# Layer norms moved from VectorE to ScalarE, and TensorE kept on zeros, in a one-core decoder layer

## What was changed

The apply step of all 48 layer norms moves to ScalarE as `Identity` with `scale = rstd` and `bias = -mean * rstd`; GpSimd computes that bias column in one more operation after its power. TensorE multiplies zeros nine times before its first projection, and 51 more times in groups of one to five between the steps of the drain. The context load shares a semaphore with the load of `x`. The call lists of TensorE, ScalarE, GpSimd and VectorE are reordered; the lists are cut here to their starts and to the drain.

```diff
+WARM_UP = 9
...
+        warm = sb("warm", [P, 512], BF16)
...
+        nmr = [sb(f"nmr{i}", [P, TILES]) for i in range(3)]
...
@@ load_ctx
-                             ).then_inc(ld_ctx[k.t], 16)
+                             ).then_inc(ld_x[k.t], 16)
...
@@ TensorE
+            def warm_up(n):
+
+                for _ in range(n):
+                    mm(ps_c[:], warm[:, 0:P], warm[:], start=True, stop=True)
+
+            def keep_warm(n):
+
+                pe.wait_ge(v_blocks, 2 * TILES)
+                for _ in range(n):
+                    mm(ps_qkv[:], warm[:, 0:P], warm[:], start=True, stop=True)
+
+            pe.wait_ge(warm_cleared, 1)
+            warm_up(WARM_UP)
...
             project_q(T[0])
             project_kv(T[0])
             mask_scores(T[0])
+            turn_v(T[0])
             score(T[0], 0)
-            turn_v(T[0])
+            project_q(T[1])
             score(T[0], 1)
-            project_q(T[1])
+            project_kv(T[1])
+            turn_v(T[1])
             shift(T[0])
...
+            turn_xq(T[14])
+            keep_warm(3)
+            up(T[14], 0)
+            turn_hq(T[12])
             turn_y(T[15])
-            up(T[14], 0)
-            down(T[11])
+            keep_warm(1)
+            down(T[12])
+            keep_warm(3)
             up(T[14], 1)
+            keep_warm(5)
             turn_xq(T[15])
-            turn_hq(T[12])
+            turn_hq(T[13])
             up(T[15], 0)
-            down(T[12])
+            keep_warm(3)
             up(T[15], 1)
-            turn_hq(T[13])
             down(T[13])
+            keep_warm(5)
             turn_hq(T[14])
+            keep_warm(3)
             down(T[14])
+            keep_warm(3)
             turn_hq(T[15])
+            keep_warm(2)
             down(T[15])
...
@@ ScalarE
+            def layernorm(k, i):
+
+                act.wait_ge(nmr_done[i], k.t + 1)
+                fn(x_ln[i][k.t][:], x_ln[i][k.t][:], ACT.Identity, bias=nmr[i][:, k.t:k.t + 1],
+                   scale=rstd[i][:, k.t:k.t + 1]).then_inc(ln_done[i], 1)
...
@@ GpSimd
                 g.tensor_tensor(rstd[i][:, k.t:k.t + 1], var_eps[i][:, k.t:k.t + 1], minus_half[:], ALU.pow
                                 ).then_inc(rstd_done[i], 1)
+                pool.wait_ge(rstd_done[i], k.t + 1)
+                g.tensor_scalar(nmr[i][:, k.t:k.t + 1], mv[i][:, k.t, 0:1], rstd[i][:, k.t:k.t + 1], -1.0,
+                                ALU.mult, ALU.mult).then_inc(nmr_done[i], 1)
...
@@ VectorE
+            v.memset(warm[:], 0.0).then_inc(warm_cleared, 1)
...
-            def layernorm(k, i):
-
-                dve.wait_ge(rstd_done[i], k.t + 1)
-                v.tensor_scalar(x_ln[i][k.t][:], x_ln[i][k.t][:], mv[i][:, k.t, 0:1], rstd[i][:, k.t:k.t + 1],
-                                ALU.subtract, ALU.mult).then_inc(ln_done[i], 1)
...
+            constants()
+            wkv_tables()
             copy_q(T[0])
+            kv_to_dmajor(T[0])
             q_to_dmajor(T[0])
-            constants()
-            kv_to_dmajor(T[0])
+            copy_q(T[1])
             max_quads(T[0])
+            kv_to_dmajor(T[1])
             max_rows(T[0])
             max_low_part(T[0])
```

More of the change, by code:

```diff
@@ L244, in decoder_layer @@
         rstd_done = [sem(f"rstd_done{i}") for i in range(3)]
+        nmr_done = [sem(f"nmr_done{i}") for i in range(3)]
         x1_ready = sem("x1_ready")
@@ L697, in _ @@
+            turn_xq(T[5])
             score(T[9], 1)
[L698 to L702, removed]
             up(T[5], 0)
             turn_y(T[6])
+            turn_hq(T[3])
             turn_v(T[10])
+            weigh_v(T[8])
+            turn_k(T[7])
             shift(T[9])
-            turn_k(T[7])
+            up(T[5], 1)
+            down(T[3])
+            turn_attn(T[8])
             project_q(T[11])
+            project_out(T[8])
@@ L749, in _ @@
[L749 to L752, removed]
+            up(T[8], 0)
+            turn_v(T[13])
+            turn_y(T[9])
             weigh_v(T[11])
-            turn_y(T[9])
-            up(T[8], 0)
+            down(T[5])
+            turn_k(T[10])
+            up(T[8], 1)
+            project_q(T[14])
             turn_hq(T[6])
             shift(T[12])
-            turn_k(T[10])
-            turn_v(T[13])
+            turn_attn(T[11])
@@ L773, in _ @@
+            turn_k(T[11])
+            score(T[13], 1)
+            up(T[9], 1)
+            turn_attn(T[12])
+            project_q(T[15])
+            project_out(T[12])
+            down(T[7])
             shift(T[13])
[L774 to L777, removed]
+            project_kv(T[15])
             mask_scores(T[14])
             score(T[14], 0)
-            turn_attn(T[12])
-            project_q(T[15])
-            score(T[14], 1)
@@ L796, in _ @@
+            up(T[11], 0)
+            weigh_v(T[14])
+            turn_v(T[15])
+            turn_y(T[12])
             mask_scores(T[15])
             score(T[15], 0)
+            turn_k(T[13])
+            up(T[11], 1)
             score(T[15], 1)
[L799 to L805, removed]
             turn_attn(T[14])
+            keep_warm(1)
+            project_out(T[14])
@@ L807, in _ @@
+            keep_warm(4)
             shift(T[15])
-            project_out(T[14])
-            up(T[11], 1)
+            turn_xq(T[12])
+            keep_warm(1)
+            up(T[12], 0)
+            turn_y(T[13])
+            weigh_v(T[15])
+            turn_k(T[14])
             turn_hq(T[9])
-            weigh_v(T[15])
-            turn_y(T[13])
-            turn_xq(T[12])
+            up(T[12], 1)
+            keep_warm(3)
             down(T[9])
-            turn_k(T[14])
-            up(T[12], 0)
+            keep_warm(1)
@@ L962, in _ @@
             now_from_past(T[0])
+            copy_v(T[3])
+            exp_scores(T[2], 1)
             exp_scores(T[2], 0)
-            exp_scores(T[2], 1)
-            copy_v(T[3])
+            round_weights(0)
+            layernorm(T[1], 0)
             exp_k(T[1])
+            layernorm(T[0], 1)
+            copy_v(T[4])
+            now_from_past(T[1])
+            round_weights(1)
+            copy_attn(T[2])
             exp_scores(T[3], 0)
             exp_scores(T[3], 1)
-            copy_attn(T[2])
@@ L970, in _ @@
[L970 to L973, removed]
+            scale_x(T[0])
             round_weights(2)
-            scale_x(T[0])
+            layernorm(T[2], 0)
+            copy_v(T[5])
+            layernorm(T[1], 1)
             exp_k(T[2])
+            copy_xq(T[0])
             copy_attn(T[3])
+            tanh_gate(T[0], 0)
+            copy_up(T[0], 0)
+            now_from_past(T[2])
             exp_scores(T[4], 1)
@@ L1014, in _ @@
-            scale_x(T[3])
+            layernorm(T[5], 0)
             copy_xq(T[3])
+            whole_h(T[1])
+            copy_v(T[8])
+            exp_k(T[5])
+            tanh_gate(T[3], 0)
             copy_up(T[3], 0)
-            scale_h(T[1])
-            copy_v(T[8])
-            tanh_gate(T[3], 0)
+            copy_attn(T[6])
+            now_from_past(T[5])
+            copy_hq(T[1])
             exp_scores(T[7], 1)
+            layernorm(T[4], 1)
+            tanh_gate(T[3], 1)
             exp_scores(T[7], 0)
-            whole_h(T[1])
@@ L1036, in _ @@
-            copy_v(T[9])
-            exp_k(T[6])
-            tanh_gate(T[4], 1)
-            copy_attn(T[7])
-            whole_h(T[2])
-            now_from_past(T[6])
+            layernorm(T[5], 1)
+            now_from_past(T[6])
+            copy_attn(T[7])
+            exp_scores(T[8], 1)
+            tanh_gate(T[4], 1)
+            exp_scores(T[8], 0)
+            scale_x(T[5])
+            copy_up(T[4], 1)
+            copy_hq(T[2])
             scale_h(T[3])
-            scale_x(T[5])
@@ L1087, in _ @@
+            scale_x(T[8])
             tanh_gate(T[7], 1)
-            scale_x(T[8])
+            copy_up(T[7], 1)
             scale_h(T[6])
+            copy_xq(T[8])
+            copy_hq(T[5])
+            tanh_gate(T[8], 0)
+            layernorm(T[10], 0)
             whole_h(T[6])
-            copy_xq(T[8])
-            copy_up(T[7], 1)
             copy_up(T[8], 0)
+            copy_v(T[13])
+            exp_k(T[10])
+            tanh_gate(T[8], 1)
+            layernorm(T[9], 1)
             copy_hq(T[6])
-            tanh_gate(T[8], 0)
@@ L1119, in _ @@
+            now_from_past(T[11])
+            copy_up(T[9], 1)
+            layernorm(T[10], 1)
+            scale_h(T[8])
+            exp_scores(T[13], 1)
+            exp_scores(T[13], 0)
             scale_x(T[10])
-            scale_h(T[8])
+            whole_h(T[8])
             copy_xq(T[10])
-            whole_h(T[8])
+            copy_hq(T[8])
             tanh_gate(T[10], 0)
+            copy_up(T[10], 0)
+            layernorm(T[12], 0)
+            layernorm(T[11], 1)
             exp_k(T[12])
+            copy_attn(T[13])
@@ L1148, in _ @@
+            layernorm(T[12], 1)
+            tanh_gate(T[11], 1)
```

(251 more changed lines are left out.)

1023 lines of the change are left out of this document (428 added, 595 removed).

## What the kernel has to compute

```python
def _layernorm(x, axis=-1, eps=1e-05):
    m = jnp.mean(x, axis=axis, keepdims=True)
    v = jnp.var(x, axis=axis, keepdims=True)
    return (x - m) / jnp.sqrt(v + eps)
...
# attention: per token, heads against heads (HD = 16)
q = apply_rope((x @ wq.T).reshape(b, s, H, HD), inv_freq)
k = apply_rope((x @ wk.T).reshape(b, s, H, HD), inv_freq)
v = (x @ wv.T).reshape(b, s, H, HD)
scores = jnp.einsum('bshd,bstd->bsht', q, k) / jnp.sqrt(jnp.float32(HD))
attn = jnp.einsum('bsht,bstd->bshd', jax.nn.softmax(scores, axis=-1), v)
...
# feed-forward: _activation_quant rounds to 8 bits per token, _weight_quant to -1, 0, 1
h = jax.nn.silu(_bitlinear(x, w1)) * _bitlinear(x, w2)
return _bitlinear(h, w3)
...
x = _layernorm(x + _L0_attn_ref(x, wq, wk, wv, wo, inv_freq))
x = _layernorm(x + _L0_xattn_ref(16, 128, 256, time_decay, time_first, x, ctx_2048))
x = _layernorm(x + _L0_ffn_ref(x, w1, w2, w3))
```

## The kernel as it stood

| | |
|---|---|
| time, median of 3 runs | 247.65 us (246.95 to 247.97) |
| the profiled execution | 247.96 us, span 246.0 us |
| TensorE (PE) busy | 205.2 us, 83% |
| VectorE (DVE) busy | 218.0 us, 89% |
| ScalarE (ACT) busy | 145.4 us, 59% |
| GpSimd (POOL) busy | 154.8 us, 63% |
| chain that ended last, by engine | DVE 54%, PE 16%, issue 15%, POOL 9% |

### One profiled run, no edit

The page is one execution under the profiler, slowest core; times in us unless marked ns, Lnnn a source line. Parts: engine busy times, 40 slices in busy tenths (PEclk is TensorE's granted clock), DMA queues, the critical chain, the costliest instruction groups (busy, mean ns, idle before and its releaser), DMA issues.

```text
span 246.0 us, 8397 instructions
## 1 busy us (share of the span) xinstructions
PE 205.2 (83%) x3298; PEld 138.2 (56%) x3298; DVE 218.0 (89%) x594; ACT 145.4 (59%) x304; POOL 154.8 (63%) x258
## 2 busy tenths in 40 slices
PE   2889999989689999999999999989888773666642
PEld 1266677657355667675776675757558552342331
DVE  2633689999999999999999999999999799989982
ACT  2315723666364758676777584759474768657750
POOL 5001036659787795677595759787668579798640
PEclk9979999999999999999999999999996899767555
DMA  6999820000000000000000000000000000101321
GB/s 203 385 334 343 238 69 3 4 0 3 3 1 3 4 3 3 3 3 0 5 3 3 4 3 0 4 3 3 0 4 3 3 1 0 44 3 43 129 85 43
DMA packets 11830, 12.22 MB, mean 50 GB/s; under 512 B 1736, under 2 KB 11016, under 8 KB 11792
## 3 DMA queue, kind: packets, MB, share of 16 engines
q1 hardware_dynamic: 11200, 11.67, 14.6%
q10 hardware_dynamic: 592, 0.03, 0.2%
HBM read 9.60 MB, written 2.10 MB: 48 GB/s over the span
## 4 chain that ended last, share of the span: by engine, by line
DVE 54%; PE 16%; issue 15%; POOL 9%; ACT 2%; DMA 2%; ACTq 1%; POOLq 0%; DVEq 0%
DVE x_res L1627 7%; DVE state L1637 5%; DVE stats L1613 5%; DVE gate L1663 4%; PE ps_qkv L420 4%; DVE quad_max L1573 3%; DVE amax_h L1669 3%; DVE den_rec L1642 3%; POOL rstd L1247 3%; DVE kvD L1567 3%; PE ps_o L491 3%; DVE o_tok L1590 2%; DVE qD L1562 2%; PE ps_s L456 2%; DMA u_bias<-first_in 2%
## 5 line engine op out<-in xcount | busy, mean ns | idle before, releaser
L1247 POOL TENSOR_TENSOR rstd<-var_eps,minus_half 128x1 f32<-128x1 f32 x48 | 29.2, 616 | 22.7 <-DVE var_eps L1621 22.5
L420 PE MATMUL ps_qkv<-wqkv,xT 128*128 128x512 f32 x64 | 32.8, 637 | 4.6 <-DVE q_tok L1551 4.6
L1262 POOL TENSOR_TENSOR hid<-gate,up_s 128x352 f32<-128x352 f32 x32 | 30.9, 969 | 4.3 <-issue 2.4
L1627 DVE TENSOR_SCALAR x_res<-x_res,mv,rstd 128x256 f32<-128x256 f32 x48 | 30.6, 647 | 3.2 <-POOL rstd L1247 3.1
L1253 POOL TENSOR_TENSOR attn<-o_tok,o_rec 128x256 f32<-128x256 f32 x16 | 10.0, 626 | 31.1 <-DVE o_rec L1595 31.1
L1218 POOL TENSOR_TENSOR frac<-state,now 128x512 f32<-128x512 f32 x16 | 19.1, 1192 | 15.6 <-DVE state L1637 13.6
L917 ACT ACTIVATE th<-ps_a,half_gate 128x352 f32<-128x352 f32 x32 | 17.6, 552 | 11.8 <-PE ps_b L546 11.4
L456 PE MATMUL ps_s<-qD,kvD 16*64 16x64 f32 x1024 | 22.6, 226 | 1.2 <-DVE kvD L1567 0.5
L414 PE MATMUL ps_qkv<-wqkv,xT 128*128 128x256 f32 x64 | 19.2, 426 | 5.3 <-DMA wqkv<-wqkv_in 4.7
L1637 DVE TENSOR_TENSOR_SCAN state<-w_tab,past 128x516 f32<-128x516 f32 x16 | 22.5, 1406 | 1.2 <-POOL past L1211 1.2
L456 PEld LDWEIGHTS ps_s<-qD,kvD 16*64 16x64 f32 x1024 | 18.3, 135 | 8.9 <-issue 7.6
(11 more groups left out here) (110 smaller groups left out, 544.5 us busy)
## 6 DMA issues: line engine op xcount, KB each, us to landing
xT<-xT_in SPq DMA_DIRECT2D x16, 128.0 KB, 5.5
x_res<-x_in SPq DMA_DIRECT2D x16, 128.0 KB, 5.4
ctxT<-ctxT_in SPq DMA_DIRECT2D x16, 128.0 KB, 5.3
out<-x_res SPq DMA_DIRECT2D x16, 128.0 KB, 1.7
w_raw<-w_in SPq DMA_DIRECT2D x2, 704.0 KB, 6.9
wqkv<-wqkv_in SPq DMA_DIRECT2D x2, 384.0 KB, 3.8
w_raw<-w_in SPq DMA_DIRECT2D x1, 640.0 KB, 8.1
wo<-wo_in SPq DMA_DIRECT2D x1, 256.0 KB, 4.5
```

The lines of the kernel that those rows point to most:

```text
L420: last = mm(ps_qkv[:], xT[k.t][:, h, :], wqkv[:, h, C:3 * C], start=h == 0, stop=h == 1)
L1247: g.tensor_tensor(rstd[i][:, k.t:k.t + 1], var_eps[i][:, k.t:k.t + 1], minus_half[:], ALU.pow).then_inc(rstd_done[i], 1)
L1262: g.tensor_tensor(hid[k.slot][:, cols], gate[k.slot][:, cols], up_s[k.slot][:, cols], ALU.mult).then_inc(hid_done[half], 1)
L1627: v.tensor_scalar(x_ln[i][k.t][:], x_ln[i][k.t][:], mv[i][:, k.t, 0:1], rstd[i][:, k.t:k.t + 1], ALU.subtract, ALU.mult).then_inc(ln_done[ ...
```

## On the chip

New time over old: 0.961, so faster.

The changed kernel took 237.69 us (median of 4, 236.82 to 239.46) against 247.81 us before: a ratio of 0.961 with a 95% interval of 0.954 to 0.967. The profiled execution took 239.46 us, its span 237.6 us, against 246.0 us before. It is the longest of the four; the other three took 1.5 to 2.6 us less, at a mean granted clock of 0.963 to 0.972 against its 0.956.

What follows compares the result with a forecast made beforehand. VectorE was taken to set the pace in the middle, with TensorE close behind, and to be fullest in the drain. Sum: 247.65 - 8 (middle) - 8 (drain) - 2 (start) + 0.3 = about 230 us, range 221 to 240.

Steps and rivals of the forecast that it cites:

- Middle, 8 us forecast: From 25 to 185 us: norms leave VectorE, TensorE becomes fullest; at most about 11 us to win, 8 us counted.
- The other side, priced at 256 us: Longer norm chains and queued norms stall strictly ordered TensorE at most of 48 norms: about 256 us; slower had chance 0.07.
- Drain, 8 us forecast: From 185 to 246 us: VectorE falls to 39.5 us, dependent chains decide; 8 us won, partly from a higher clock.
- Start, 2 us of gain forecast: First 25 us: a higher clock, worth at most 1.8 us, together with the new order gains 2 us.
- The bound itself: Start: the granted clock of 0.93 over 25 us is worth at most 1.8 us.
- What the move adds: 48 ScalarE passes at about 0.51 us and 48 GpSimd operations at about 0.45 us, on engines with room.
- The last norm's chain: End of the kernel: each norm's chain grows by about 0.3 us, and the last one pays it in full.

## Looking back

### Why the prediction held, and where its sum was wrong

The forecast was 230 us, between 221 and 240; the time was 237.7 us, against 247.8 us before. Three stretches are told apart below: the start, up to tile 2's key and value projection; the middle, from there to the last such projection, tile 15's; and the drain, whose second part begins with the last matmul of tile 15's output projection.

The main cause of the gain is that the norms left VectorE and the lists were reordered for it, both together: the middle fell from 150.4 to 140.8 us, and with either part alone it was 149.2 us or more. The drain, shorter by 6.1 us, comes second. What is missing to the forecast is a loss of 7.3 us at the start, in the traced execution, which I had booked as a gain of 2 us.

- **Middle, 8 us forecast, 9.6 us measured.** I forecast that VectorE, rid of the norms, would hand the place of the fullest engine to TensorE. It did: TensorE is busy for 97% of the middle, VectorE for 92% instead of 97%. But I gave the whole credit to the move. The old lists with the norms on ScalarE have a middle of 153.4 us, the new lists with the norms on VectorE one of 149.2 us, the kernel before 150.4 us and both parts together 140.8 us. Neither part alone brings more than 1.2 us of the 9.6. With the norms moved alone the kernel took 253.3 us, 1.8% more than before. That the forecast of the middle came close was therefore partly luck: my sum had no term for the new lists in the middle, and without them the move loses.
- **The other side, priced at 256 us.** I named as the strongest way to a slower kernel that strict lists stall on the longer chain of each norm. That is what the move alone ran into, though it was chiefly VectorE that stalled and not TensorE as I wrote: VectorE waited 10.3 us for norms on ScalarE, TensorE 4.5 us, and the time was 253.3 us. It did not occur in the change, whose new lists put other work between a norm and its first reader; VectorE's wait is 1.5 us there.
- **Drain, 8 us forecast, 6.1 us measured** (28.8 + 41.7 us before, 29.1 + 35.3 us after). I counted on VectorE's relief first and the clock second, and both were needed. With the first copy of the queries put back in front, so that the start is mended, leaving out the 51 products of zeros does this: the granted clock of the drain's second part is 0.61 instead of 0.99, that part is 3.2 us longer, and the time is 0.947 of before instead of 0.929. So about half of the 6.1 us hangs on the products. The other 3 us belong to the move and the new lists; with the norms moved alone the drain took 72.8 us, longer than the 70.5 us before. The chain that ended last, its pieces summed by engine, suggests why the clock matters only now. In the second part it ran before the change for 24.3 us over VectorE and 1.9 us over TensorE, although the clock was 0.65. After the change VectorE has 10.6 us of it, ScalarE 12.4 and TensorE 2.3; without the products TensorE has 11.3 us. No run put the products into the old lists, so that they would gain little there is read from the chain and not shown.
- **Start, 2 us of gain forecast, 7.3 us of loss measured. This is the step that failed.** I took the recorded mean clock of 0.93 as the bound and "the new order" as a gain, without following the order: the diff puts the constants and tables ahead of the first copy of the queries, TensorE needs that copy, and it stood idle for 3.7 us, after which its clock was at half until about 28 us. With that one call put back in front, tile 2's projection starts at 24.6 us instead of 32.4 us and the kernel takes 231.4 us, close to the forecast. Of these 7.8 us about 2.5 us are the wait and 5.3 us the clock, an estimate from one execution that had the wait without the long low clock.
- **The bound itself was misread.** I had read from the mean clock of the first 25 us that a full clock there is worth at most 1.8 us. Before the change the clock column said 1.00 from 8 to 10 us, yet four matmuls that started at 7.96 us took 3.78 us, and the same four took 2.00 us at 18.55 us: the first ones ran at the lower of the clock's two levels, 1.2 GHz. They alone lost 1.8 us that the column does not show. The Trainium skill, "TensorE: Matmul & The Clock Gate", "Seeing it yourself", warns that clock events in a trace of this chip have been seen to be unreliable; this trace agrees, as the durations contradict the column. The same page of the Trainium skill, "What's actually happening", says that the clock is either half or full; the stretches here that lie at one level, 0.50 and 1.00, agree, and values between are means over a change.
- **What the move adds** was estimated at 0.51 and 0.45 us per norm, for the pass on ScalarE and the column on GpSimd, and measured at 0.60 and 0.35 us. In the middle these engines are busy for 75 and 79%, and no cost shows there. In the second part of the drain the norm on ScalarE is the largest line of the chain that ended last, 16.7%, and the part closes with eight such norms in a row, 4.1 us. The last norm's chain, from the start of its epsilon step to the start of its apply step, grew from 0.82 us to 1.25 us (0.3 forecast).

Not settled is how the 3 us of the drain that do not hang on the products divide between the move and the new lists: in the run with the norms back on VectorE the places of the norms were mine and made VectorE wait, so its drain says nothing.

### What to carry to other kernels

When work moves to another engine under strict call lists, count on the gain only if the lists leave other work between the moved step and its first reader; without that the relieved engine waits for what it gave away, here 10.3 us. Read the first calls of each list as a chain of their own: one call too late there left TensorE idle for 3.7 us, and the half clock that followed cost about twice as much as the wait. Nine products of zeros ahead of that idle stretch did not prevent it. Before paying for a higher clock, look whether TensorE is on the chain that ends last: in the drain it was there for 1.9 us before the change, and for 11.3 us with VectorE relieved and the clock low.

### What the runs showed of the hardware

- After 3.7 us of idle TensorE ran at 1.2 GHz for about 20 us although it was busy for most of that time (3.35, 3.63, 4.00 and 3.19 us of four stretches of 4 us). After 1.6 us of idle, with the first copy put back, the dip was over within some 4 us; in another execution with that copy in front and 0.97 us of idle the projection ran at full rate at once (1.98 us). In an execution with a wait of 3.2 us and no products of zeros at the start the clock was up again by about 15 us, judged by the durations. So the length of the dip varies, and idle time alone does not fix it.
- Matmuls on zeros hold the clock up: 51 of them, on a bank that nothing else used any more, kept the second part of the drain at a granted clock of 0.99, where it was 0.59 and 0.61 without them.
- The times scatter less with both sets of zeros: 230.0 to 231.5 us with both and the first copy put back, 231.5 to 237.0 us without those at the start, 233.1 to 241.0 us without those in the drain. That the zeros are the cause is not shown: the kernel before, which has none, stayed within 3.3 us.
